# A transformer layer on one core: the preamble and the front of the second block rearranged, token ids loaded as rows, one gate spread by TensorE, and the last block ended in halves

### Which function is being tuned?

```python
h = pe[ids]
h = h + attention(layernorm(h))      # retention in steps of two tokens, W is 128x384, bias b
x = layernorm(h)
probs = softmax(x @ Wg)              # 8 experts
top_p, _ = top_k(probs, 2);  top_p = top_p / sum(top_p)
for i in range(2):                   # every expert, with the input scaled by each of the two gates
    w_in = x * top_p[..., i:i + 1]
    hid = gelu(einsum('btd,edf->ebtf', w_in, W1) + b1)
    out = out + einsum('ebtf,efd->btd', hid, W2) + b2_sum
h = h + out
```

### Which lines change?

- The ids of the blocks after the first come as 64 rows of 128 numbers in one load ahead of the big weights; VectorE makes them float, TensorE transposes them, VectorE copies them back as integers.
- The ten tiles of q, k and v go through five PSUM banks instead of three. ScalarE copies all of them out, where VectorE did tiles 4 to 9; GpSimd adds the bias to v alone. The biases of q and k are added by ScalarE when it copies q and k of a later block.
- VectorE normalises all four tiles of block 0's input; two of them were ScalarE's. Five idle matmuls go ahead of the transpose of that input.
- TensorE spreads the smaller gate alone, after chunk 1 where it was both after chunk 3; ScalarE makes the other as 1 minus it.
- In block 0 the front of block 1 has tables of its own: q is turned after chunk 7 (4 before), k after 8 (5 before). Two mixes go at chunks 8 and 9 instead of 10 and 11.
- In the last block VectorE makes the last two sums, the last chunk's mix is a plain fp32 one, and bias, transpose, residual and store go in two halves.

```diff
-FIRST_LATER = 3
+FIRST_POOL_AT = dict(POOL_AT, rstd=14, exp=22)
+FIRST_DVE_AT = dict(DVE_AT, att0=8, att1=9, att2=10, h_mid=13, stats=14, moments=15, x_lo=21, top=23, gate=25)
+FIRST_ACT_AT = dict(ACT_AT, q=4, k=5, norm=16, x_hi=19, gate_rows=26)
+FIRST_PE_AT = dict(PE_AT, q=7, k=8, scores0=10, scores1=11, attended=14, xT=21, logits=24, gate_rows=28)
+FIRST_SPREAD = 1
+FIRST_MIXES = range(8, 10)
+FIRST_MIXES_REST = 12
...
-            sp.dma_start(ids[:, TILES:], tok_v[:, TILES:]).then_inc(ids_in, 16)
-            for j in TAB_STORE_ORDER:
-                if j < TAB_EARLY:
-                    sp.wait_ge(tab_ok, j // TAB_STORE + 1)
-                else:
-                    sp.wait_ge(tab_late_ok, j - TAB_EARLY + TAB_STORE)
+            for j in range(0, tab_tiles, TAB_STORE):
+                sp.wait_ge(tab_ok, j // TAB_STORE + 1)
...
-                pair = tab[:, j:j + TAB_STORE, D:]
+                pair = tab[:, j:j + TAB_STORE, COLS_V]
...
             tab_rows(range(0, 2))
             w1_high(range(0, 1))
-            tab_rows(range(2, TAB_EARLY))
-            w1_high(range(1, EXPERTS))
-            normalise(0, 0)
+            tab_rows(range(2, TAB_FIRST))
+            w1_high(range(1, 4))
+            tab_rows(range(TAB_FIRST, tab_tiles))
             x_high(0, 0)
+            w1_high(range(4, EXPERTS))
...
-            for k in range(TOPK):
-                copy(gate_all[:, 0, k, :], acc[k], first_gates_psum, k + 1, first_gates_ok)
+            copy(gate_all[:, 0, 1, :], acc[1], first_gates_psum, 1, first_gates_ok)
+
+            act.activation(gate_all[:, 0, 0, :], acc[1][:], ACT.Identity, bias=top_exp[:, 0, 0:1],
+                           scale=-1.0).then_inc(first_gates_ok, 1)
...
+            dve.wait_ge(ids_in, 16)
+            dve.tensor_copy(ids_rows_f[:], ids_rows[:]).then_inc(ids_float, 1)
...
             moments(moments_ok)
-            tab_late(range(TAB_EARLY, TAB_EARLY + 2))
+            w1_low(range(1, 3))
             dve.wait_ge(rstd_ok, 1)
-            for t in range(TILES // 2, TILES):
+            for t in range(TILES):
...
-                                  ALU.subtract, ALU.mult).then_inc(row_half_normed, 1)
-            tab_late(range(TAB_EARLY + 2, tab_tiles))
-            w1_low(range(1, 3))
+                                  ALU.subtract, ALU.mult).then_inc(x_normed, 1)
+            w1_low(range(3, 4))
             low(x_lo[:, 0], even[:], x_hi[:, 0], x_hi_ok, 1, x_lo_ok)
-            w1_low(range(3, 4))
...
-            for c in range(CHUNKS - LO_LAG, CHUNKS):
-                if c in SPLIT_CHUNKS:
-                    s_low(blocks - 1, c)
-            finish(blocks - 1, 1)
+            for c in range(CHUNKS - END_SUMS, CHUNKS):
+                dve.wait_ge(g_ok, (blocks - 1) * CHUNKS + (c + 1))
+                dve.tensor_tensor(sum_slot(c), sum_slot(c), part_slot(c), ALU.add).then_inc(end_s_ok, 1)
+            dve.wait_ge(stored, (blocks - 1) * 16)
+            for r in range(HALVES):
+                dve.wait_ge(end_y_psum, r + 1)
+                dve.tensor_tensor(o[:, 2 * r:2 * r + 2], (even, odd)[r][:, r * SEQ:(r + 1) * SEQ].rearrange("p (t d) -> p t d", d=D),
+                                  h_mid[:, 1, 2 * r:2 * r + 2], ALU.add).then_inc(end_o_ok, 1)
...
                     hidden(b, par, c)
-                    if c >= LAG:
-                        if c == LAG and first(b):
+                    if first(b) and c in FIRST_MIXES:
+                        if c == FIRST_MIXES[0]:
                             te.wait_ge(w2_lo_ok, 1)
+                        mix(b, par, MIX_ORDER[c - FIRST_MIXES[0]])
+                    elif c >= (FIRST_MIXES_REST if first(b) else LAG):
                         mix(b, par, MIX_ORDER[c - LAG])
                     elif not first(b):
                         mix(b - 1, nxt, MIX_ORDER[CHUNKS + c - LAG])
-                    if first(b) and c == ZBUFS - 1:
+                    if first(b) and c == FIRST_SPREAD:
                         spread_first_gates()
```

More of the change, by code:

```diff
@@ L68 @@
 HI_LAG, LO_LAG = 2, 4
+END_SUMS = 2
+HALVES = 2
 SCORE_W = 3 * P
@@ L85 @@
 TAB_HALVES = (slice(0, 5), slice(5, 10))
[L86 to L87 removed]
+TAB_FIRST = 5
 WARM_UPS = 12
+WARM_BETWEEN = 5
 TAB_STORE = 2
[L90 removed]
 TAB_PARTS = (slice(0, 112), slice(112, 125))
@@ L269, in await_sum @@
                 b, c = b - 1, c + CHUNKS
-            if IN_DMA_SUM[c]:
+            if b == blocks - 1 and c >= CHUNKS - END_SUMS:
+                eng.wait_ge(end_s_ok, c - (CHUNKS - END_SUMS) + 1)
+            elif IN_DMA_SUM[c]:
                 eng.wait_ge(dma_sum_ok, (b * len(DMA_SUMS) + (1 + DMA_SUMS.index(c - c % DMA_RUN))) * 16)
@@ L273, in await_sum, with split @@
                 eng.wait_ge(s_ok, b * POOL_SUMS + (1 + IN_DMA_SUM[:c].count(False)))
+        def split(b, c):
+            return c in SPLIT_CHUNKS and not (b == blocks - 1 and c == CHUNKS - 1)
         def await_mix(eng, b, c):
@@ L349, in _ @@
             run_blocks((sp, body))
-            store(blocks - 1)
-            sp.wait_ge(stored, 16 * blocks)
+            for r in range(HALVES):
+                sp.wait_ge(end_o_ok, r + 1)
+                sp.dma_start(out_v[:, (blocks - 1) * TILES + 2 * r:(blocks - 1) * TILES + 2 * r + 2, :],
+                             o[:, 2 * r:2 * r + 2]).then_inc(stored, 16)
+            sp.wait_ge(stored, 16 * (blocks - 1 + HALVES))
         @block.gpsimd
@@ L399, in add_bias @@
             def add_bias(j):
[L400 removed]
+                pair = tab[:, j:j + TAB_STORE, COLS_V]
                 pool.wait_ge(tab_raw, j + TAB_STORE)
[L402 to L403 removed]
+                pool.tensor_tensor(pair, pair, b_all[0:tab_p, 2 * D:].rearrange("p (o d) -> p o d", o=1).broadcast_to(
+                    [tab_p, TAB_STORE, D]), ALU.add).then_inc(tab_ok, 1)
             pool.memset(minus_half[:], -0.5).then_inc(pool_consts, 1)
@@ L421, in _ @@
             pool.wait_ge(const_in, 48)
-            add_bias(0)
+            for j in range(0, 3 * TAB_STORE, TAB_STORE):
+                add_bias(j)
             rstd_of(moments_ok, var_eps_ok, rstd_ok, 0)
-            shift_of(0)
-            add_bias(2)
+            for j in range(3 * TAB_STORE, tab_tiles, TAB_STORE):
+                add_bias(j)
             exps(0)
-            pool.wait_ge(ids_in, 16)
+            pool.wait_ge(ids_ok, 1)
             take_ids(1)
@@ L434, in body @@
             def body(b, par, rows_left=True, front_left=True):
+                at = FIRST_POOL_AT if first(b) else POOL_AT
                 for c in range(CHUNKS):
-                    if rows_left and c == POOL_AT["gather"][0]:
+                    if rows_left and c == at["gather"][0]:
                         await_ids(b + 2)
@@ L439, in body @@
                         pool.wait_ge(dma_sum_ok, (b * len(DMA_SUMS) + DMA_SUMS.index(c - DMA_RUN)) * 16)
-                    if not IN_DMA_SUM[c]:
+                    if not IN_DMA_SUM[c] and not (b == blocks - 1 and c >= CHUNKS - END_SUMS):
                         add(b, c)
@@ L443, in body @@
                         dma_add(b, c - DMA_RUN)
-                    if rows_left and c == POOL_AT["ids"]:
+                    if rows_left and c == at["ids"]:
                         take_ids(b + 2)
-                    if rows_left and c in POOL_AT["gather"]:
-                        t = POOL_AT["gather"].index(c)
+                    if rows_left and c in at["gather"]:
+                        t = at["gather"].index(c)
                         gather(rows[:, par, t, :], table_d, t)
-                    if front_left and c == POOL_AT["rstd"]:
+                    if front_left and c == at["rstd"]:
                         rstd_of(moments_ok, var_eps_ok, rstd_ok, b + 1)
                         shift_of(b + 1)
-                    if front_left and c == POOL_AT["exp"]:
+                    if front_left and c == at["exp"]:
                         exps(b + 1)
@@ L466, in copy, with biased @@
                 act.activation(dst, bank[:], ACT.Copy).then_inc(done, 1)
+            def biased(dst, bank, row, ready, count, done):
+                act.wait_ge(ready, count)
+                act.activation(dst, bank[:], ACT.Identity, bias=cols[:, row:row + 1]).then_inc(done, 1)
             def normalise(a, par):
-                act.wait_ge(shift_ok, a + 1)
-                for t in range(TILES // 2 if first(a) else TILES):
+                act.wait_ge(shift_ok, a)
+                for t in range(TILES):
                     act.activation(xn[:, t, :], h_mid[:, par, t, :], ACT.Identity, bias=minus_shift[:, t:t + 1],
@@ L525, in _ @@
             copy(xT[:], even, row_xT_psum, 1, row_xT_ok)
-            act.wait_ge(q_psum, 1)
-            act.activation(qT[:], odd[:], ACT.Identity, bias=cols[:, ROW_BQ:ROW_BQ + 1]).then_inc(q_ok, 1)
+            biased(qT[:], odd, ROW_BQ, q_psum, 1, q_ok)
             tab_turned(1)
@@ L560, in body @@
                         s_high(b - 1, CHUNKS + c - HI_LAG)
```

(109 more changed lines are left out.)

26 lines of the change are left out of this document (16 added, 10 removed).

### What did one profiled run look like?

How to read it: one execution, slowest core, us unless ns; L and a number is a source line. 1 busy time by engine, 2 the same in 40 slices (tenths; PEclk the granted TensorE clock), 3 DMA queues, 4 the chain that set the end, 5 groups by cost and what they waited for, 6 DMA issues and landing times.

```text
span 909.8 us, 10780 instructions
## 1 busy us (share of the span) xinstructions
PE 887.4 (98%) x3486; PEld 603.0 (66%) x3486; DVE 831.6 (91%) x1264; ACT 706.2 (78%) x818; POOL 630.5 (69%) x606
## 2 busy tenths in 40 slices
PE   6699999999999999999999999999999999999998
PEld 4466766667667666766667676666766766676664
DVE  5889989999998999999899998999999899999985
ACT  2568888787878878788787888878787887878884
POOL 3458768786776777577686766778577677746755
PEclk9889999999999999999999999999999999999999
DMA  7844352534525254343535425353452525424351
GB/s 230 179 97 98 73 125 61 129 78 93 104 63 116 66 127 93 70 107 68 128 70 115 103 61 117 68 126 74 94 105 67 125 53 128 92 47 88 68 101 35
DMA packets 42972, 87.32 MB, mean 96 GB/s; under 512 B 11886, under 2 KB 22130, under 8 KB 42915
## 3 DMA queue, kind: packets, MB, share of 16 engines
q0 software_dynamic: 18752, 66.33, 35.6%
q1 hardware_dynamic: 24162, 20.30, 7.7%
HBM read 29.47 MB, written 6.82 MB: 40 GB/s over the span
## 4 chain that ended last, share of the span: by engine, by line
PE 95%; DVE 2%; DMA 1%; POOL 1%; issue 1%; SPq 0%; ACT 0%; POOLq 0%
PE acc L900 36%; PE z L805 13%; PE z L807 13%; PE z L806 13%; PE acc L806 3%; PE acc L807 3%; PE acc L805 3%; PE even L812 2%; PE odd L863 1%; PE odd L847 1%; PE odd L849 1%; PE odd L848 1%; PE even L833 1%; PE odd L812 1%; POOL rows L366 1%; PE odd L833 1%
## 5 line engine op out<-in xcount | busy, mean ns | idle before, releaser
L498 ACT ACTIVATE ring<-ring,cols 128x1024 f32<-128x1024 f32 x512 | 573.6, 1144 | 154.2 <-DVE ring L687 152.4
L687 DVE TENSOR_TENSOR ring<-z,w_raw 128x1024 f32<-128x1024 f32 x512 | 604.3, 1214 | 39.4 <-DMA ring<-ring 16.3
L397 POOL TENSOR_TENSOR ring<-ring 128x512 f32<-128x512 f32 x320 | 445.3, 1434 | 197.3 <-ACT ring L498 109.6
L900 PE MATMUL acc<-ring,w_sb 128*128 128x512 f32 x768 | 391.1, 592 | 0.0
L805 PE MATMUL z<-x_hi,w_hi 128*128 128x512 f32 x512 | 336.4, 657 | 2.6 <-DVE ring L687 2.5
L807 PE MATMUL z<-x_hi,w_lo 128*128 128x512 f32 x512 | 203.1, 397 | 0.0
L806 PE MATMUL z<-x_lo,w_hi 128*128 128x512 f32 x512 | 202.9, 396 | 0.0
L900 PEld LDWEIGHTS acc<-ring,w_sb 128*128 128x128 f32 x768 | 145.0, 189 | 36.1 <-issue 2.6
L805 PEld LDWEIGHTS z<-x_hi,w_hi 128*128 128x128 f32 x512 | 98.0, 191 | 82.1 <-issue 58.4
L806 PEld LDWEIGHTS z<-x_lo,w_hi 128*128 128x128 f32 x512 | 98.2, 192 | 75.4 <-issue 71.8
L599 DVE TENSOR_TENSOR s_lo<-ring,s_hi 128x512 fp32r<-128x512 f32 x128 | 114.4, 894 | 7.8 <-ACT s_hi L462 7.8
(11 more groups left out here) (116 smaller groups left out, 554.8 us busy)
## 6 DMA issues: line engine op xcount, KB each, us to landing
ring<-ring POOLq DMA_DIRECT2D x96, 512.0 KB, 4.6
w_raw<-gate_by_token SPq DMA_DIRECT2D x15, 512.0 KB, 3.6
out_h<-w_raw SPq DMA_DIRECT2D x16, 256.0 KB, 2.3
row_q_k_v_by_id<-ring SPq DMA_DIRECT2D x5, 448.0 KB
w_raw<-in_L_ffn_W SPq DMA_DIRECT2D x1, 2048.0 KB, 8.5
rows<-row_q_k_v_by_id,ids_now POOLq DMA_INDIRECT x60, 4.1
ring<-in_L_tok_pe SPq DMA_DIRECT2D x2, 280.0 KB
row_q_k_v_by_id<-ring SPq DMA_DIRECT2D x5, 52.0 KB
```

The lines of the kernel that those rows point to most:

```text
L397: pool.tensor_tensor(sum_slot(c), sum_slot(c), part_slot(c), ALU.add).then_inc(s_ok, 1)
L498: act.activation(both_slots(c), both_slots(c), ACT.Gelu, bias=b1_col[:, c:c + 1]).then_inc(g_ok, 1)
L687: dve.tensor_tensor(both_slots(c), both, gate_all[:, par], ALU.mult).then_inc(zs_ok, 1)
L900: mm = te.matmul(acc[par][:], w2_sb[:, c, :], sum_slot(c), **ends)
```

### How fast was the old version?

| | |
|---|---|
| median of 3 runs | 912.83 us (912.63 to 912.97) |
| the profiled execution | 911.56 us, span 909.8 us |
| TensorE (PE) busy | 887.4 us, 98% of the span |
| VectorE (DVE), ScalarE (ACT), GpSimd (POOL) busy | 831.6, 706.2, 630.5 us |
| granted TensorE clock, mean | 0.994 |
| PE busy and granted clock, 34 to 42 us | 5.96 of 8.00 us, 0.84 |
| PE busy and granted clock, 42 to 52 us | 5.62 of 10.00 us, 0.66 |
| PE, DVE busy, 52 to 62 us | 9.50, 9.70 of 10.00 us |
| PE, DVE busy, 102 to 157 us (one block) | 55.00, 51.26 of 55.00 us |
| PE, DVE busy, 834 to 889 us | 55.00, 50.44 of 55.00 us |

### What did the forecast say?

From about 60 us TensorE is never idle, so only its start and what follows its last mix count; VectorE paces block 0's first ten chunks. Gains 2.1 + 3.4 + 0.8 = 6.3 us give 906.5 us, range 904.0 to 909.6.

### What happened to the run time?

Run time stayed within half a per cent, down by 0.27%.

The changed kernel takes 910.07 us, median of 11 runs (909.7 to 911.91), beside 912.91 us for the kernel before in the same comparison: a ratio of 0.9973, 95% interval 0.9964 to 0.9982. It is faster, by 2.8 us where 6.3 us were forecast, and lies outside the range.

The account below looks back on a forecast made before the run.

Parts of the forecast that it names:

- VectorE sets the pace of the first chunks: Block 0's first ten chunks, without mixes: VectorE sets the pace, one scale taking 1.15 us (five in 5.75 us).
- the early mixes would only fill idle slots: Block 0, chunks 8 and 9: the mixes fill slots that TensorE has idle and add nothing to the sum.
- q's later place takes the wait away: Block 0, q after chunk 7: TensorE's 4.38 us wait for gathered rows goes, VectorE has no gap, 3.4 us gained.
- The sooner load of ids and store of the table: Before block 0's chunks: table stored some 2 to 3 us sooner, so gathered rows land at about 44.5 us.
- scale 0 comes 2.1 us sooner: Block 0's first scale on VectorE: starts at about 38.3 us instead of 40.43 us, 2.1 us gained.
- the input's transpose: Block 0's input: transposed about 1 us sooner, as VectorE normalises all four tiles and ScalarE no longer comes late.
- the halved spread: Gate spreading on TensorE before scale 0: halved from 1.95 us, another 1 us gained.
- The prediction named this with up to 1 us: First chunks: a thin TensorE load may hold its clock low and cost up to 1 us of the gain.
- nothing of this could be lost later: After the first chunks: no later block has slack in TensorE where the 2.1 and 3.4 us could be lost.
- The prediction's strongest way to the other side: Block 0: block 1's front puts a wait of some 8 us into TensorE's order, kernel 915 us; slower given 0.04.
- the end is worth 0.8 us: Last block's end: overlapping halves save about 0.6 us and the sums on VectorE about 0.2 us.
- The halves: Last block's end: bias, transpose and residual, 0.69, 0.63 and 0.69 us in turn, overlap in halves for about 0.6 us.

### Why was the prediction wrong?

The main cause of the measured outcome lies in block 0, in the new places of block 1's front there (its q, k, attention, layer norm and gates, made between the chunks of block 0). They take away TensorE's wait of 4.38 us for block 1's gathered rows, which makes most of the 3.37 us by which TensorE starts chunk 16 sooner than before; and they lose 1.75 us of this lead again before block 1 begins, so that 1.62 us are left. Two comparisons in which nothing but these places (and those of the first two mixes) differs show both halves. With the new places alone in the kernel before, TensorE is 3.06 us ahead at chunk 16 and 1.36 us ahead at block 1. With the old places put back in the changed kernel it is 2.72 us behind the changed kernel at chunk 16 and 0.96 us behind at block 1. Between these points TensorE is idle for 1.17 and 1.24 us in the two kernels with the new places, and for 0.03 us in each of the two with the old ones.

Of the medians, the new places alone bring 1.5 us (911.29 us) and the change without them 2.1 us (910.65 us). The intervals of the two ratios, 0.9976 to 0.9994 and 0.9973 to 0.9991, overlap, and the two gains do not add up to 2.8 us; how the gain is shared between the places and the preamble is not shown.

In the profiled pair the sum is: scale 0 (VectorE's first scale of a chunk, z times both gates) 0.35 us later, 3.86 us won from there to scale 6, 1.98 us lost from there to the last scale, 0.33 us won at the end. That is 1.86 us, where 2.1 + 3.4 + 0.8 = 6.3 us were forecast: scale 0 makes 2.45 us of the difference, the later loss 1.98 us and the end 0.47 us, and the wait gave 0.46 us more than forecast.

**That VectorE sets the pace of the first chunks, at 1.15 us a scale: right.** Eight scales took 9.14 us. That the early mixes would only fill idle slots was not quite so: at chunk 9 TensorE stood 1.02 us for the low part that its mix needs. No run separates what this cost.

**That q's later place takes the wait away, worth 3.4 us: right there.** From scale 0 to scale 6 it took 6.80 us where it took 10.66. The sooner load of ids and store of the table, which the forecast counted on, was hardly needed for it: with the new places alone TensorE waited only 0.55 us for the rows, and scale 6 was 4.01 us ahead. The store did come sooner, but then the gather stood behind GpSimd's exponentials, and the last of its four instructions started at 42.14 us where it started at 43.36. As an estimate, with the 3.72 us that its rows took to land before, they landed at 45.9 us, not at the 44.5 us that were forecast.

**That scale 0 comes 2.1 us sooner: this step failed**, it came 0.35 us later, at 40.78 us. Other profiled executions of the same code had it at 39.76, 40.96 and 42.68 us, none near the 38.3 us that were forecast. Of the two halves of the step, the input's transpose came 0.74 us later (31.78 us, 31.04 before) where 1 us sooner was forecast, and the halved spread took 2.08 us, no less than the 1.95 us of before. Two things were not in the sum.

- GpSimd and VectorE slow each other. VectorE's work on W1 was moved beside GpSimd's power, which took 1.34 us instead of 1.02, and GpSimd's bias sums fell beside the normalising, four instructions in 1.94 us. With the two kept apart they took 1.02 and 1.12 us, and the way from the statistics to the transpose was 1.49 us shorter. The Trainium skill's page "SBUF — State Buffer", section "Who interferes with whom", has it that a VectorE instruction with two SBUF inputs contends with a GpSimd one that reads SBUF, as does a `tensor_scalar` in a two-port mode. The trace agrees on the first, with the power's 1.34 us beside VectorE's subtraction of two SBUF tensors; the normalising is a `tensor_scalar` and was slowed, but no run shows its mode. The scales, which read one input from PSUM, kept 1.21 us beside GpSimd's sums.
- The clock of TensorE was 0.60 in the mean from 34 to 42 us, with TensorE at its lower level of 1.2 GHz for most of it, after it had stood 1.79 us for the normalising. The prediction named this with up to 1 us, but left it out of the sum. The logits took 1.55 us and the spread 2.08 us for half of the matmuls that took 1.95 us before. With seven more idle matmuls in that gap the clock stayed full in the profiled execution, they took 1.06 and 1.16 us, and scale 0 came at 39.29 us; the lead was still there at the end (1.49 us of the span). The median, 909.69 us, was only 0.4 us below the changed kernel's, as only 2 of its 11 runs had a mean granted clock of 1.000.

**That nothing of this could be lost later: this step failed too.** From scale 6 to 26 VectorE was idle 4.03 us where it had been idle 2.58, and busy 0.64 us longer. Its new waits were 0.95 us for the DMA sum of the first two chunks, whose slots the ninth scale writes again, and 1.11 us for the exponentials, which GpSimd's chunk 22 puts behind a sum and a DMA issue. The first of them did not reach TensorE, which worked from 51 to 68 us without a wait of over 0.1 us. What reached it came later, in stretches where TensorE had no wait before: 0.15 and 0.53 us at 68 to 70 us, after an `s_lo` (VectorE's low part of a sum) of 1.19 us in place of 0.68, and 0.45 us at 85.26 us, for the gates that waited for the exponentials. That TensorE has no slack later on was read from the trace of before; with the new places it had some. The prediction's strongest way to the other side, new places that put a wait of some 8 us into TensorE's order, came true in small.

To move the exponentials one chunk forward took the 1.11 us away and cost 3.25 us on one `s_lo` that met five sums of GpSimd: 912.28 us. VectorE, GpSimd and TensorE have little slack against each other here, so a lead of one engine becomes a wait for the next.

**That the end is worth 0.8 us: mis-sized.** With the end as before put back, the last scale to the end took 12.12 us against 11.80: 0.3 us. The halves were sized about right, at 0.6 us: bias, transpose and residual took 0.30 us less, and the rest of the span after them 0.24 us less. The term that failed is the sums on VectorE: with them and the plain fp32 mix of the last chunk, the way from the last scale to the bias took 7.41 us instead of 7.20, where 0.2 us less was forecast.

The profiled pair differs by 1.86 us and the medians by 2.8. The granted clock accounts for the direction of this difference: the 54 runs of before that list it have a mean of 0.9925, the 11 of after 0.9954. As an estimate, from the kernel with seven more idle matmuls, whose runs go from 908.35 us at 1.000 to 911.7 at 0.992 in the mean, 0.001 of clock is 0.42 us; the 0.0029 are then 1.2 us, near half of the gain. That the shorter waits of TensorE are what keeps its clock up is argued and not shown; no run separates it, nor this share from that of the waits.

### What carries over to other kernels?

When a wait on the path is taken away, follow the engine that it frees to the next thing it needs (a slot, a sum by DMA, another engine's small instruction), up to where the pace is steady, and count the lead on the engine that sets the pace there: here over half of TensorE's 3.37 us was lost within sixteen chunks. Work moved in time is also work moved beside other work: see what GpSimd does during a VectorE instruction with both inputs in SBUF before giving it a new place. And in a part of a kernel where TensorE waits much, compare executions of like granted clock, and look at what the half clock falls on.

### What did the runs show of the hardware?

- An `s_lo` (two SBUF inputs, 128x512) took 0.68 us alone, and 1.19 and 1.45 us beside GpSimd's sums in block 0 of the changed kernel. It took 4.70 us when it began during five sums without a pause, of some 1.5 us each, and ended 0.56 us after the last. It was held for several instructions of GpSimd, not for one.
- The small power of 128x4 on GpSimd is slowed too, 1.02 to 1.34 us, and bias sums of 125x256 from 0.7 us to 1.5 us each beside VectorE's subtraction of two SBUF tensors.
- The same program differs by over 3 us from run to run with the mean granted clock: 908.2 us at 1.000 and 911.97 us at 0.992 for the kernel with seven more idle matmuls, all on one core with nothing else changed. Up to scale 0 the changed kernel and those with the places or the end put back run the same code, and their profiles have scale 0 at 40.78, 39.76 and 40.96 us.
